# SyncE: the spread rows of two norms issued in front of the last half image's heads

### What is the reference?

```python
# layer 0: attention, 8 heads of 16 channels, 1024 pixels as tokens
hid = group_norm(x, 32 groups) * norm_w + norm_b
q, k, v = qkv_w @ hid + qkv_b
a = softmax((q * scale)^T (k * scale)) @ v        # per image and head
x = x + proj_w @ a + proj_b
# layer 1: 1x1 convolution and a hidden layer of 512
h = gelu(x * rsqrt(mean_c(x^2) + eps) * norm1_w)
x = x + conv_w @ h + conv_b
h = x * rsqrt(mean_c(x^2) + eps) * norm2_w
x = x + ffn_w2 @ gelu(ffn_w1 @ h + ffn_b1) + ffn_b2
```

### What was edited?

SyncE waits for and issues two spreads, of row 1 of chain 1 and of row 1 of chain 2, at the start of the slot of image 16, ahead of the heads, and no longer in `lead_in(3)` behind them. The transfers, their sizes, their semaphores and all other engines' programs are as before.

```diff
             def slot(b, parity, half, part=None):
                 u = b * 2 + half
+                if b == IMAGES:
+
+                    sp.wait_ge(normed1_ready, 3)
+                    spread(1, 1, inv_rms1, inv1_in)
+                    sp.wait_ge(normed2_ready, 1)
+                    spread(2, 1, inv_rms2, inv2_in)
                 if has_unit(u - 1) and part in (None, 0):
                     at_least(sp, acc_taken, u * NT)
...
                     spread(2, 0, inv_rms2, inv2_in)
                 if part == 3:
-                    sp.wait_ge(normed1_ready, 3)
-                    spread(1, 1, inv_rms1, inv1_in)
-                    sp.wait_ge(normed2_ready, 1)
-                    spread(2, 1, inv_rms2, inv2_in)
                     denominators(IMAGES - 1)
```

### Where does the old version spend its time?

The page is one execution under the profiler, slowest core; times in us unless marked ns, Lnnn a source line. Parts: engine busy times, 40 slices in busy tenths (PEclk is TensorE's granted clock), DMA queues, the critical chain, the costliest instruction groups (busy, mean ns, idle before and its releaser), DMA issues.

```text
span 1671.1 us, 29681 instructions
## 1 busy us (share of the span) xinstructions
PE 1604.6 (96%) x10602; PEld 672.4 (40%) x10602; DVE 1452.0 (87%) x2415; ACT 1340.2 (80%) x2478; POOL 333.3 (20%) x411
## 2 busy tenths in 40 slices
PE   4999999999999999999999999999999998799999
PEld 2433333333333333333333333333333333355555
DVE  4999999999999999999999999999999993455552
ACT  2288888888888888888888888888888887466664
POOL 3101111111111111111111111111111140222220
PEclk8699999999999999999999999999999999899999
DMA  6133333333333333333333333333333321324332
GB/s 117 30 47 59 60 59 60 59 59 59 59 59 60 59 60 58 60 59 59 59 60 59 60 59 60 47 59 47 60 46 60 46 62 32 98 96 115 100 93 75
DMA packets 58610, 105.91 MB, mean 63 GB/s; under 512 B 32864, under 2 KB 33632, under 8 KB 58464
## 3 DMA queue, kind: packets, MB, share of 16 engines
q1 hardware_dynamic: 56160, 95.64, 33.6%
q10 hardware_dynamic: 2304, 8.39, 1.2%
HBM read 34.48 MB, written 9.05 MB: 26 GB/s over the span
## 4 chain that ended last, share of the span: by engine, by line
PE 89%; ACT 5%; DVE 3%; issue 1%; DMA 1%; SPq 1%; POOL 1%; ACTq 0%; DVEq 0%; POOLq 0%
PE psum L737 32%; PE psum L721 20%; PE psum L706 15%; PE psum L852 7%; PE psum L632 4%; ACT probs L989 4%; DVE maxes L1100 2%; PE psum L624 2%; PE psum L823 2%; PE psum L825 2%; PE psum L824 2%; PE psum L669 2%; PE psum L860 1%; DMA values<-inv_rms_rows 1%; SPq L362 1%
## 5 line engine op out<-in xcount | busy, mean ns | idle before, releaser
L1100 DVE TENSOR_REDUCE maxes<-psum 128x1 f32<-128x512 f32 x2048 | 1271.3, 683 | 52.5 <-PE psum L706 44.6
L989 ACT ACTIVATE probs<-psum 128x512 f32<-128x512 f32 x2048 | 1093.8, 602 | 196.6 <-PE psum L721 178.0
L706 PE MATMUL psum<-k_stack,q_stack 62*128 62x512 f32 x2048 | 698.3, 442 | 1.6 <-DVE maxes L1100 0.9
L721 PE MATMUL psum<-q_stack,k_stack 64*128 64x512 f32 x2048 | 690.2, 438 | 4.7 <-ACT probs L989 3.7
L737 PE MATMUL psum<-probs,values 128*32 128x512 f32 (+1 forms) x5120 | 573.8, 520 | 22.1 <-ACT probs L989 22.1
L721 PEld LDWEIGHTS psum<-q_stack,k_stack 64*128 64x128 f32 x2048 | 326.1, 185 | 320.9 <-ACT probs L989 278.3
L706 PEld LDWEIGHTS psum<-k_stack,q_stack 62*128 62x128 f32 x2048 | 333.6, 188 | 251.8 <-DVE maxes L1100 188.9
L737 PEld LDWEIGHTS psum<-probs,values 128*32 128x32 f32 x5120 | 100.7, 108 | 225.1 <-issue 141.1
L852 PE MATMUL psum<-probs,first_weights 128*128 128x512 f32 x256 | 119.9, 612 | 5.7 <-ACT probs L999 5.7
L485 POOL CAST parts<-neg_max 128x16 fp32r<-128x16 f32 x64 | 13.6, 212 | 553.9 <-DVE neg_max L1079 553.9
L999 ACT ACTIVATE probs<-psum,params_sb 128x512 f32<-128x512 f32 x128 | 81.6, 686 | 20.6 <-PE psum L825 14.4
(11 more groups left out here) (97 smaller groups left out, 918.6 us busy)
## 6 DMA issues: line engine op xcount, KB each, us to landing
q_stack<-q_high SPq DMA_DIRECT2D x128, 128.0 KB, 4.0
k_stack<-k_high SPq DMA_DIRECT2D x128, 128.0 KB, 5.2
values<-inv_rms_rows SPq DMA_DIRECT2D x32, 512.0 KB, 5.0
x_sb<-in_x SPq DMA_DIRECT2D x16, 512.0 KB, 7.4
q_stack<-q_low SPq DMA_DIRECT2D x64, 128.0 KB, 6.3
k_stack<-k_low SPq DMA_DIRECT2D x64, 128.0 KB, 7.0
q_stack<-rows SPq DMA_DIRECT2D x512, 2.0 KB
attn<-raw SPq DMA_DIRECT2D x128, 64.0 KB, 2.3
```

The lines of the kernel that those rows point to most:

```text
L706: nc.tensor.matmul(bank_of(max_place[tile]), q_stack[used, place, p, chunk % 4, chunk // 4, :], k_stack[used, place, p, HALF * key_half:HA ...
L721: nc.tensor.matmul(psum[:, tile % BANKS, :], k_stack[used, place, p, 128 * chunk:128 * chunk + 128], q_stack[used, place, p, :, t, :], sta ...
L989: nc.scalar.activation(probs[:, tile % 8, :], psum[:, tile % BANKS, :], ACT.Exp, scale=SCALE).then_inc(probs_ready, 1)
L1100: nc.vector.tensor_reduce(maxes[:, chunk // 4, j, 4 * p + chunk % 4, key_half:key_half + 1], bank_of(max_place[max_tile(u, s, k)]), axis=A ...
```

### What were the times without the change?

| | value |
|---|---|
| time, median of 3 (range) | 1673.44 us (1673.0 to 1673.46) |
| the profiled execution's own time | 1673.08 us |
| its span in the trace | 1671.1 us |
| PE busy | 1604.6 us (96%) |
| DVE busy | 1452.0 us (87%) |
| ACT busy | 1340.2 us (80%) |
| mean granted TensorE clock | 0.981 of full |

### What was expected?

The prediction took TensorE to be starved by two late spreads: 4.5 us of gap, 1.5 and 1.2 us of low clock, together 7.2, so 1673.4 - 7.2 = 1666.2; predicted 1666.3 us, range 1664.5 to 1669.5.

### Did it help?

Run time stayed within half a per cent, down by 0.43%.

The changed kernel takes 1666.42 us (median of 5; 1665.36 to 1667.43) against 1673.44 us (median of 5; 1672.67 to 1675.83): 7.0 us less, ratio 0.9957 with a 95% interval of 0.9942 to 0.9971. In the experiments further down each variant has a median of 5 or 10 executions, and the kernel before one of 26, 1674.05 us (1671.51 to 1676.58).

A forecast was written before the change was run, and what follows sets the result against it.

The forecast's parts named there:

- Both rows land before the heads can start, and the heads keep their times: SyncE's two moved spreads, the first issued at about 1400 us, land by about 1411, before the last heads (about 1416).
- The idle 4.5 us in front of the convolution go: On TensorE, the convolution of image 2 follows the `down` product ending at 1424.62 us without a gap: 4.5 us saved.
- The low clock goes with the gap: 1.5 us on the product, 1.2 us on the convolution: TensorE behind the gap: next product about 3.5 instead of 5.01 us, six convolution products 1.4 instead of 2.6 us.
- The second term: TensorE's six convolution products of image 2 take 1.4 instead of 2.6 us at full clock: 1.2 us saved.
- The gain reaches the end, since the loop of the next norms starts as much earlier: The chain ending TensorE's gap at 1455 us starts as much earlier; TensorE is full from 1464 us: 1666.2 us.
- What the wait held: VectorE waits for the spreads in norm_behind(1), and so does image 2's split behind it (1.23 us in the chain).
- The way to a slower kernel: TensorE's low clock moves behind the next gap, about 20 us longer: costs 10 us against 7, 1676 us; slower 0.02.

### Why was the prediction right, and where it was inexact?

The main cause of the gain of 7.0 us (1673.44 to 1666.42): a row that VectorE's program needs was issued behind eight head transfers on SyncE (at 1422.0 us, landing at 1426.7), though it could go at 1404.3. Everything behind it in VectorE's order was held, and with it TensorE, which stood idle for 4.54 us and then ran at a lower clock. With only this row (for the second norm of image 1) moved ahead of the heads the kernel took 6.0 us less; with only the other row (for the first norm of image 3) 2.1 us less.

- *Both rows land before the heads can start, and the heads keep their times.* So it was. The second row had landed by 1408.07 us (about 1411 predicted), and the heads start 0.6 us after ScalarE's last copy of the attention (to `raw`) starts in both kernels. VectorE's second norm of image 0 came 0.3 us later by that count, which is no more than it varies between kernels that leave this part alone (0.5 us over four). The prediction counted the rows' 4.65 us before from 1421.41; they run from the issue of the second row at 1422.02 to 1426.67, which changes no term of its sum.
- *The idle 4.5 us in front of the convolution go.* Counted from ScalarE's last copy, the convolution starts 4.57 us earlier.
- *The low clock goes with the gap: 1.5 us on the product, 1.2 us on the convolution.* 1.58 us (5.01 to 3.43) and 1.56 us (2.93 to 1.37, starts of the chain 1429.17 to 1432.10 and 1424.05 to 1425.42). The second term was too small: I took 0.43 us for each of six products at the low clock, but the first, behind the gap, took 0.80. A part of that is not the clock: at full clock, behind a gap of 0.81 us, the same first product took 0.50 us where those behind it took 0.23. The cause was tried by itself: with 18 discarded products in the gap and nothing else changed, the granted clock over the stretch of 1429 to 1438 us was 1.00 in place of 0.66, and the product took 3.70 us. The Trainium skill's page "TensorE: Matmul & The Clock Gate", in "Part 1: The HAM clock gate", has one state at half rate after idling and one at full rate under load, and, for a product of 512 columns, 427 against 216 ns from one start to the next. The trace agrees with the two levels (1.2 and 2.4 GHz), at 0.43 and 0.23 us.
- *The gain reaches the end, since the loop of the next norms starts as much earlier.* The sum was 7.2 us; 7.7 us were won up to the sums of squares. Of these 0.5 us went back: the product behind TensorE's next gap took 5.96 us where it took 5.45. This term was not in the prediction, and with the too small clock term it cancels: that 1666.3 us lay so near to 1666.42 is in part luck. The end of the span lies 7.25 us earlier by this count, the medians 7.0 us.
- *What the wait held.* The prediction named only the split that the convolution needs. That was incomplete. With the split put in front of the waiting norm on VectorE, and SyncE left as it was, the kernel took 1673.93 against 1674.05 us, within the noise: TensorE's idle time moved behind the convolution (4.21 us, for VectorE's first output half, which stands behind the two norms and empties the bank that the next product fills) and the product after it took 6.14 us. The gain needs the whole of VectorE's program to go on. The same page of the Trainium skill, in "Architectural detail: the array is 16× 32×32, not 1× 128×128", calls VectorE's queue a strict FIFO (first in, first out); the trace before agrees, where the split's input from ScalarE was complete at 1421.73 and the split ran at 1427.89, behind the norm.
- *The way to a slower kernel*, a low clock that lasts some 20 us behind the next gap, did not come. The clock does fall at the next gap, as before (mean 0.80 over 1438 to 1455 us after; 0.92, and 0.78 over 1455 to 1464, before), but the mean over 1455 to 1464 us is 1.00 after, and 1.00 over 1464 to 1656.

### What carries over to other kernels?

Where a queue serves several consumers in program order, look in its timeline for a transfer whose inputs are long complete and which stands behind a wait for something else; then ask which wait of an in-order engine it ends, and follow everything behind that wait, not only its first customer. Here moving the customer gave nothing that could be measured, and moving the transfer 7.0 us. Add the slower products behind an idle gap on TensorE to its price (here 4.57 us of waiting and 3.14 us of slower products, nearly all of it the clock), but expect a later gap to take a part of it back.

### What was not expected of the hardware?

After the 2.98 us gap (with the row for the norm of image 3 moved alone) the clock was still at its upper level for the convolution's first two products and fell in the third, while TensorE was working (0.50, 0.24, 0.32 and then 0.43 us each); after the 4.54 us gap before it was low within the convolution from the start (0.80 and then 0.43 us each). Behind gaps of 1.31 us, and of 0.81 and 0.57 us, it stayed up.

The eight products behind TensorE's later gap, which lasted 5.4 to 5.7 us in all six kernels, took 5.45 us before, 5.96 after, and 5.42, 5.19, 5.97 and 6.26 us with one row moved (two runs), the split moved, and the gap filled. This doesn't go with whether the earlier clock was kept (5.42 and 6.26 where it was). What sets it was not tried; it moves a sum of this kind by up to 1 us.
